# A vision tower's choice of features: one stage for 64 images, or two groups of 32 images inside the two loops

### What is the reference?

```python
def _L0_tok_ref(x, w_proj, b_proj, ln_gamma, ln_beta):
    ...
    h = jnp.einsum('bnd,de->bne', p, w_proj) + b_proj
    return _layernorm(h, ln_gamma, ln_beta)
...
def _L0_ffn_ref(x, w1, w2, w_mfc, w_proj):
    ...
    K = 4 * N_EMBD
    def _topk_mask(ck, k):
        probs = jax.nn.softmax(ck, axis=-1)
        _, idx = jax.lax.top_k(probs, k)
        b = jnp.arange(probs.shape[0])[:, None]
        return jnp.zeros_like(probs).at[b, idx].set(1.0)
    pooled = x.mean(axis=1)
    ck = jax.nn.relu(pooled @ w1.T) @ w2.T
    mask = _topk_mask(ck, K)
    h = jnp.einsum('btd,fd->btf', x, w_mfc) * mask[:, None, :]
    h = jax.nn.relu(h)
    out = jnp.einsum('btf,ef->bte', h, w_proj)
    return out
h = _L0_tok_ref(x, ...)
h = h + _L0_attn_ref(_layernorm(h, axis=-1), ...)
h = h + _L0_ffn_ref(_layernorm(h, axis=-1), ...)
```

### Which lines change?

The images fall into two groups of 32. An image's scores now lie in four partitions of 768 columns (`FQ`), and one choice serves 32 images. The functions of the choice are cut into 30 parts, `choose(group, part)`, which the loops call one per step: group 0's in the first loop from step 40 on (`SELECT_FROM`), group 1's in the second loop's steps 0 to 29. In a round VectorE and ScalarE count for one trial bound each; the search has 9 rounds for the high and 11 for the low half.

The sums no longer stay in SBUF: SyncE's queue stores each image's (`keep_fresh`) to a DRAM tensor, `stream`, and the second loop loads it back (`load_back`) into a ring of 8 images, `h1`. The copy of the sums on GpSimd is gone. Images are loaded into three buffers in place of two, the first loop has a lag of 9 steps in place of 8, and several parts of it move by one step. The weight table is written in 24 pieces of 128 rows in place of 32 of 96, from two buffers. The pooled sums have moved from the projection's PSUM bank to the transposes'.

```diff
-    NCH = FH // P
-    NG = 2 * NCH
+    GROUPS = 2
+    GB = B // GROUPS
+    QUARTERS = P // GB
+    FQ = F // QUARTERS
+    NCH = FQ // P
+    NG = QUARTERS * NCH
     ROW = 4 * E
-    CHUNK = 2 * F // B
+    CHUNK = P
...
     UN = 4
     BANK = 512
-    TRIALS = 4
-    ROUNDS = 7
+    TRIALS = 2
     COUNTED = TRIALS // 2
-    assert N % 2 == 0 and K % (P * LO // 32) == 0 and B % UN == 0 and 2 * B == P and HALF <= P
+    HIGH_ROUNDS, LOW_ROUNDS = 9, 11
+    ROUNDS = HIGH_ROUNDS + LOW_ROUNDS
+    FARTHEST = 88.0
+    XBUF = 3
+    HRING = 8
+    FRING = 3
+    SPAN = FQ // 2
+    assert N % 2 == 0 and K % (P * LO // 32) == 0 and B % UN == 0 and GB * QUARTERS == P and HALF <= P
     table = nc.dram_tensor("ffn_table", (F, ROW), F16, kind="Internal").ap()
+    stream = nc.dram_tensor("stream", (B, HALF, 2 * E), F32, kind="Internal").ap()
     tok_rows = w_tok.rearrange("(r j) e -> r j e", j=PATCH)
     out_rows = out.rearrange("b (h t) e -> b t h e", h=2)
...
...
-        resid = sb("resid", [P, 2 * B, E])
...
+        h1 = sb("h1", [P, HRING, 2, E])
...
-        LAG1 = 8
+        LAG1 = 9
         LAG2 = 4
-        def over_images(eng, unroll, lag, body, after=None):
...
+            def keep_fresh(m):
+                sp.wait_ge(resid_ready, m + 1)
+                sp.dma_start(stream[m, :, :], summed(m).rearrange("p h e -> p (h e)")).then_inc(fresh_kept[m % FRING], 16)
+            def step1(m):
+                move_planes(m)
+                if m + XBUF < B:
+                    load_x(m + XBUF)
+                if 0 <= m - TAB_FROM - 4 < CHUNKS:
+                    store_tab(m - TAB_FROM - 4)
+                if 0 <= m - TAB_FROM < CHUNKS:
+                    load_tab(m - TAB_FROM)
+                if m >= LAG1:
+                    keep_fresh(m - LAG1)
+            for m in range(B):
+                step1(m)
+            for m in range(B - LAG1, B):
+                keep_fresh(m)
+            def load_back(m):
+                r = m % HRING
+                at_least(sp, final_ready, m - HRING + 1)
+                sp.dma_start(h1[0:HALF, r, :, :].rearrange("p h e -> p (h e)"), stream[m, :, :]).then_inc(back_in[r], 16)
+            def store(m):
+                f = m % FRING
                 sp.wait_ge(final_ready, m + 1)
-                sp.dma_start(out_rows[bass.ds(m, 1), :, :, :].rearrange("b t h e -> (b t) h e"),
-                             fresh[0:HALF, p, :, :]).then_inc(stored[p], 16)
-            with sp.Fori(0, B // 2) as i:
-                for p in range(2):
-                    store(2 * i + p, p)
-            for p in range(2):
-                sp.wait_ge(stored[p], 16 * (B // 2))
+                sp.dma_start(out_rows[m:m + 1, :, :, :].rearrange("b t h e -> (b t) h e"),
+                             summed(m)).then_inc(stored[f], 16)
+            sp.wait_ge(resid_ready, B)
+            for f in range(FRING):
+                sp.wait_ge(fresh_kept[f], 16 * len(range(f, B, FRING)))
+            for m in range(HRING - 1):
+                load_back(m)
+            for m in range(B):
+                store(m)
+                if m + HRING - 1 < B:
+                    load_back(m + HRING - 1)
+            for f in range(FRING):
...
                 at_least(pool, h1_ready, m)
...
+            def step1(n, on):
+                if on(-1):
+                    low_x(n + 1)
                 if on(6):
                     sum_products(n - 6)
+                if on(2):
+                    affine(n - 2)
+                if on(6):
                     denominators(n - 6)
...
+            low_x(0)
+            over_images(6, step1, after={1: affine_weights})
...
+            def count_signs(g, r):
+                act.wait_ge(trial_ready, g * (ROUNDS + 2) + r + (1 if r < HIGH_ROUNDS else 2))
+                nc.scalar.activation(signs, key, ACT.Sign, bias=trials[:, 1:2], scale=-1.0,
+                                     accum_out=counts[:, 1:2]).then_inc(count_act, 1)
...
+            def choose(g, k):
+                if 4 <= k < 4 + HIGH_ROUNDS:
+                    count_signs(g, k - 4)
+                if k == 4 + HIGH_ROUNDS:
+                    sum_exponents(g)
+                if k == 5 + HIGH_ROUNDS:
+                    log_of_sum(g)
+                if 5 + HIGH_ROUNDS <= k < 5 + ROUNDS:
+                    count_signs(g, k - 5)
             act.wait_ge(wtok_landed, 16 * N_WTOK)
...
+            def step1(n, on):
+                choose(0, n - SELECT_FROM - 1)
+                if on(-2):
+                    high_x(n + 2)
+                if 0 <= n - TAB_FROM - 1 < CHUNKS:
+                    high_tab(n - TAB_FROM - 1)
                 if on(6):
-                    attention_sums(n - 6, p)
-                if p == 1 and on(3):
-                    high_tab(i - 1)
-                if on(2) or on(8):
-                    sqrt_of_var(n - 1)
+                    attention_sums(n - 6, n % 2)
+                if on(1) or on(8):
+                    sqrt_of_var(n)
                 if on(4):
-                    normalise_h1(n - 4, n - 1)
+                    copy_hnT(n - 4)
                 if on(6):
                     attention_roots(n - 6)
...
+            over_images(LAG1, step1, after={0: high_wq, 2: copy_w2T})
...
+            def step2(n, on):
                 if on(4):
                     relu(n - 4)
                 if on(3):
                     copy_fnT(n - 3)
+                choose(1, n)
+                if on(3):
                     copy_wT(n - 3)
-            over_images(act, UN, LAG2, step2)
...
-            def add_attention(m, p):
+            def add_attention(m):
                 dve.wait_ge(proj_done, m + 1)
-                dve.wait_ge(hn_ready, m + 1)
-                at_least(dve, pool_done, m - 1)
-                at_least(dve, fresh_copied, m - 1)
-                nc.vector.tensor_tensor(fresh[0:HALF, p, :, :],
+                at_least(dve, pool_done, m - FRING + 1)
+                at_least(dve, fresh_kept[m % FRING], 16 * (m // FRING))
+                nc.vector.tensor_tensor(summed(m),
...
+            def count_below(g, r):
+                dve.wait_ge(trial_ready, g * (ROUNDS + 2) + r + (1 if r < HIGH_ROUNDS else 2))
+                nc.vector.tensor_scalar(unread[0], key, trials[:, 0:1], 0.0, ALU.is_lt, ALU.add,
+                                        accum_out=counts[:, 0:1]).then_inc(count_ready, 1)
+            def narrow(g, r):
+                starts = 1 if r < HIGH_ROUNDS else 2
+                turn = r + LOW_ROUNDS - HIGH_ROUNDS if r < HIGH_ROUNDS else r - HIGH_ROUNDS
+                rounds = g * ROUNDS + r
+                dve.wait_ge(bound_ready, g * (ROUNDS + 2) + r + starts)
                 nc.vector.tensor_scalar(
                     next_trials[:, :], offsets[:, turn + 1, :],
                     bound[:, :], None, ALU.add).then_inc(next_ready, 1)
-                dve.wait_ge(total_done, r + 1)
-                nc.vector.scalar_tensor_tensor(out=kept[:, :], in0=ps[:, CROSS, 0:TRIALS], scalar=1.0,
+                dve.wait_ge(total_done, rounds + 1)
+                nc.vector.scalar_tensor_tensor(out=kept[:, :], in0=cross(0, TRIALS), scalar=1.0,
                                                in1=limits[:, :], op0=ALU.mult, op1=ALU.is_lt,
                                                accum_out=steps_up[:, :]).then_inc(kept_ready, 1)
-                dve.wait_ge(kept_ready, r + 1)
-                dve.wait_ge(next_ready, r + 1)
+                dve.wait_ge(kept_ready, rounds + 1)
+                dve.wait_ge(next_ready, rounds + 1)
                 size = step_size[:, turn:turn + 1]
                 nc.vector.scalar_tensor_tensor(out=trials[:, :], in0=size.to_broadcast([P, TRIALS]),
                                                scalar=steps_up[:, :], in1=next_trials[:, :], op0=ALU.mult,
@@ -1015,89 +1024,145 @@
                 nc.vector.scalar_tensor_tensor(out=bound[:, :], in0=size, scalar=steps_up[:, :], in1=bound[:, :],
                                                op0=ALU.mult, op1=ALU.add).then_inc(bound_ready, 1)
-            def start_search():
-                nc.vector.memset(bound[:, :], 0.0).then_inc(bound_ready, 1)
-                nc.vector.tensor_copy(trials[:, :], offsets[:, 0, :]).then_inc(trial_ready, 1)
-            dve.wait_ge(consts_set, 1)
-            start_search()
-            for r in range(ROUNDS):
-                search_round(r, r, 1)
...
+            def tie_counts(g):
+                dve.wait_ge(bound_ready, (g + 1) * (ROUNDS + 2))
+                dve.wait_ge(count_act, (g + 1) * ROUNDS)
+                then(nc.vector.tensor_copy(bound_low[:, :], bound[:, :]))
+                then(nc.vector.tensor_scalar(kth_bits[:, :], bound_high[:, :], 16, None, ALU.logical_shift_left))
+                then(nc.vector.tensor_tensor(kth_bits[:, :], kth_bits[:, :], bound_low[:, :], ALU.bitwise_or))
+                kth = kth_bits[:, :].bitcast(F32)
+                dve.wait_ge(log_sum_ready, g + 1)
```

(231 more changed lines are left out.)

634 lines of the change are left out of this document (250 added, 384 removed).

### What does the profiler show before the change?

The page is one execution under the profiler, slowest core; times in us unless marked ns, Lnnn a source line. Parts: engine busy times, 40 slices in busy tenths (PEclk is TensorE's granted clock), DMA queues, the critical chain, the costliest instruction groups (busy, mean ns, idle before and its releaser), DMA issues.

```text
span 1279.1 us, 35708 instructions
## 1 busy us (share of the span) xinstructions
PE 1080.9 (85%) x12640; PEld 1008.6 (79%) x12640; DVE 958.3 (75%) x3118; ACT 781.5 (61%) x2300; POOL 806.4 (63%) x953
## 2 busy tenths in 40 slices
PE   0689999999999999997731139999999999999998
PEld 0588888888888888886611139999999999899998
DVE  2457887777787778777468977877878778787784
ACT  2367777777777777775337415555555555555554
POOL 3457777777777777773100047777777777777773
PEclk9889999999999999998655559999999999999999
DMA  6786777777777677740000025555555555555553
GB/s 132 174 189 161 176 186 171 172 185 175 172 174 187 169 175 185 175 129 7 1 1 1 0 65 165 167 168 171 166 169 167 169 167 170 172 163 169 168 168 112
DMA packets 167749, 185.25 MB, mean 145 GB/s; under 512 B 30795, under 2 KB 149046, under 8 KB 167574
## 3 DMA queue, kind: packets, MB, share of 16 engines
q1 hardware_dynamic: 142998, 107.47, 34.9%
q0 software_dynamic: 24576, 75.52, 20.3%
HBM read 158.93 MB, written 14.35 MB: 135 GB/s over the span
## 4 chain that ended last, share of the span: by engine, by line
issue 26%; POOL 25%; PE 14%; DVE 13%; ACT 10%; DMA 6%; SPq 3%; DVEq 0%; ACTq 0%; POOLq 0%
POOL arena L560 24%; DMA arena<-ffn_table,index 5%; DVE stats L793 3%; PE ps L1265 2%; PE ps L1228 2%; PE ps L1266 2%; SPq L405 1%; ACT hn L586 1%; PE ps L1231 1%; DVE fresh L865 1%; DVE tab_rows L917 1%; PE ps L1229 1%; PE ps L1230 1%; PE ps L1233 1%; DVE mv L804 1%
## 5 line engine op out<-in xcount | busy, mean ns | idle before, releaser
L560 POOL DMA_INDIRECT arena<-ffn_table,index x384 | 395.8, 1031 | 228.2 <-issue 222.1
L504 POOL TENSOR_TENSOR work<-arena,work 128x1568 f16<-128x1568 f32 x64 | 203.6, 3181 | 98.1 <-ACT work L595 98.1
L749 ACT ACTIVATE work<-ps 128x392 f16<-128x392 f32 x192 | 95.5, 497 | 191.7 <-PE ps L1234 151.1
L1428 PE MATMUL ps<-arena,work 128*98 128x192 f16 x768 | 189.4, 247 | 10.7 <-DVE work L1149 9.1
L1208 PE MATMUL ps<-wtok_h,work 128*98 128x192 f16 x768 | 192.6, 251 | 0.0
L1210 PE MATMUL ps<-wtok_h,work 128*98 128x192 f16 x768 | 192.6, 251 | 0.0
L1209 PE MATMUL ps<-wtok_l,work 128*98 128x192 f16 x768 | 192.6, 251 | 0.0
L1430 PE MATMUL ps<-arena,work 128*98 128x192 f16 x768 | 188.9, 246 | 0.0
L1429 PE MATMUL ps<-arena,work 128*98 128x192 f16 x768 | 188.9, 246 | 0.0
L741 ACT ACTIVATE work<-ps 128x768 f16<-128x768 f16 x192 | 148.7, 809 | 28.1 <-PE ps L1401 25.8
L1127 DVE TENSOR_TENSOR index<-groups_f,ps 32x6 uint32<-32x6 f32 x256 | 38.8, 151 | 101.4 <-DMA arena<-ffn_table,index 98.5
(11 more groups left out here) (229 smaller groups left out, 3607.4 us busy)
## 6 DMA issues: line engine op xcount, KB each, us to landing
arena<-in_x_dram SPq DMA_DIRECT2D x384, 196.0 KB, 3.9
work<-work SPq DMA_DIRECT2D x192, 49.0 KB, 2.0
out_dram<-fresh SPq DMA_DIRECT2D x64, 147.0 KB
arena<-ffn_table,index POOLq DMA_INDIRECT x384
ffn_table<-tab_rows SPq DMA_DIRECT2D x32, 144.0 KB, 4.2
wm_in<-in_L_ffn_w_mfc_dram SPq DMA_DIRECT2D x32, 72.0 KB, 3.4
wf_a<-in_L_ffn_w_proj_dram SPq DMA_DIRECT2D x32, 48.0 KB, 3.2
wf_b<-in_L_ffn_w_proj_dram SPq DMA_DIRECT2D x32, 24.0 KB, 3.1
```

What stands on the lines that cost most here:

```text
L504: pool.tensor_tensor(x_l[0:KX, p, :, :, :], by_pairs(p), x_h[0:KX, p, :, :, :], ALU.subtract).then_inc(x_l_ready, 1)
L560: pool.indirect_dma_start(gathered[g][:, s, :], None, table, bass.IndirectOffsetOnAxis(index[g % 2][:, s:s + 1], 0)).then_inc(rows_in[g], 16)
L1428: nc.tensor.matmul(o, hid_h[:, s, half], w_high, start=(s == 0), stop=False)
```

### What were the times without the change?

| what | before |
|---|---|
| median of 3 runs | 1282.36 us (1281.81 to 1283.94) |
| the profiled execution | 1280.94 us, its span 1279.1 us |
| TensorE busy | 1080.9 us, 85% of the span |
| VectorE busy | 958.3 us, 75% |
| ScalarE busy | 781.5 us, 61% |
| GpSimd busy | 806.4 us, 63% |
| moved by DMA | 185.25 MB |

### Faster or slower?

Slower: a run takes 19.4% more time than it did.

The kernel became slower: 1529.41 us (1528.95 to 1532.64, 4 runs) against 1282.09 us (1280.12 to 1283.94), a ratio of 1.1935 with a 95% interval of 1.191 to 1.1959. The profiled execution took 1532.64 us, its span is 1530.8 us.

What follows compares the result with a forecast made beforehand. TensorE was taken to set the pace in both loops, with the choice of features alone between them. 1282 - 105 + 35 - 10 = 1202 us, between 1165 and 1245.

Steps and rivals of the forecast that it cites:

- the step that priced the first loop: First loop: the choice costs VectorE 50 us per group against about 56 us idle; 15 to 20 us would show.
- VectorE's 54 idle us of 260: First loop before the change: VectorE's idle time, taken as room for one group's choice, 50 us of VectorE work.
- The gain: Between the loops: 110 us of choice running alone leaves, about 5 us of drain is added, so about 105 us go.
- The choice's price: Both loops: of each group's 50 us of VectorE work, 15 to 20 us show, 35 us together.
- The 10 us that were to come back: Whole kernel: some 10 us return because TensorE's clock falls for a shorter time and images are loaded three deep.
- The DMA traffic hides: Both loops: the stream's 19 MB go through DMA queues 0.73 and 0.59 busy and should hide.
- The way to a slower kernel: Both loops: if every round showed in full, 124 us against 105, about 1300 us; chance of slower 0.07.

### Why was the prediction wrong?

The prediction was 1202 us, between 1165 and 1245, with 0.91 for faster; measured were 1529.41 us. Its gain was there. What failed was the step that priced the first loop: it added up VectorE's new work, compared it with VectorE's idle time, and let 15 to 20 us show in each loop. The first loop got 325 us longer, more than half of it by a ring of waits, which a sum of busy times does not hold.

- **The main cause: the weight table's two buffers and the place of their stores in SyncE's order close a ring of waits.** ScalarE fills a buffer only when the store of the piece two before has landed. The change has SyncE issue that store one step later in its order than the step in which ScalarE asks for it, behind the step before, in which a load waits for VectorE's part of the same table, and behind the nine DMAs of an image. So one turn of ScalarE, VectorE, SyncE and DMA is needed per step: 19.9 us for each of the first 21 steps, against 8.6 us before. With nothing altered but the stores issued two steps earlier, the kernel took 1347.35 instead of 1529.41 us: 182 of the 247 us lost. In the kernel before, a piece came only every second step, and its store stood ahead of the next piece's loads in SyncE's order. The prediction did not speak of the table at all, and so put its price at nothing, though both halves of the ring stand in the change: two buffers and a store four steps behind its load. No busy share could show it: in these steps no engine is busy for more than 63% of the time.

- **The second cause: a small VectorE instruction that meets GpSimd's long subtraction ends only when the subtraction does.** In the new order of the step the layer norm's 98x6 product and its 98x4 copy come beside GpSimd's 3.2 us instruction; where one of the two began inside that instruction, as 55 of 129 did from 100 us on, it ended within 0.04 us of it. The two together took VectorE 182 us in the first loop, against 43 us before, when none of them began inside it from 100 us on. The prediction took VectorE's 54 idle us of 260 as room for the choice; the change filled this room with waiting that the profile counts as busy. With the early store and the subtraction cut into four instructions, the same work and a little more GpSimd time, the two took 49 us and the kernel 1255.72 us, 92 us less than with the early store alone, and 2.2% less than before the change (ratio 0.9778, 0.9754 to 0.9802). TensorE's granted clock rose too, from a mean of 0.940 to 0.968; how much of the 92 us came by way of it is not shown. The Trainium skill bears on this on its page SBUF — State Buffer, section Who interferes with whom: "A DVE instruction with two SBUF inputs contends with a GpSimd instruction that reads SBUF". The traces agree: the product reads two SBUF tensors and took up to 2.92 us beside the subtraction, while the reciprocal of one tensor in front of it, of the same size, averaged 175 ns. Of copies the same section says that they can be held up too, in some of VectorE's modes; no run here shows in which mode the 98x4 copy ran.

- **The gain: about right.** The prediction let 110 us of a choice that ran alone go, and 5 us come for reading the stream back. The gap from the end of the first loop to the first result of the second went from 136 to 39 us: 97 us against the forecast 105.

- **The choice's price: too small.** 35 us were forecast for both groups. In the second loop, where neither cause above is at work, it cost about 24 us: that loop got so much longer, 22 us of it before its 28th image was done, while the choice ran. In the first, with the table's stores two steps earlier and the subtraction in four pieces, the steps with a part of the choice took 11.0 us against 8.2 without; over the 17 steps measured that is 48 us. So 70 us or so, twice the forecast. The counts themselves cost what they should, 1.0 us for 768 columns.

- **The 10 us that were to come back: not seen.** The prediction let TensorE's clock fall for a shorter time, and images loaded three deep help. In the changed kernel the granted clock fell for longer: its mean was 0.876 over the span against 0.932 before, and 0.70 from 200 to 300 us, where the steps take 19.9 us. What the three buffers are worth, no run shows.

- **What is left without the two causes.** With the early store and the subtraction in four pieces, the first loop was 50 us longer than before the change, the gap 97 us shorter and the second loop 19 us longer. So the two loops cost 69 us, where the prediction's terms for them, 35 and -10, came to 25; with the 8 us that the gap gave less than forecast, that is nearly the whole distance from 1202 to 1255.72 us.

- **The DMA traffic hides, as forecast, as far as the runs show.** With the early store and the subtraction in four pieces, the first loop's steps with neither table nor choice took 8.2 us with the stream's stores in them, and the second loop's steps behind the choice 7.9 us with its loads in them, against 8.6 us (with a piece of the table every second step) and 8.0 us before the change. With the stream's stores taken off SyncE's queue and the ring left in, the kernel took 1531.15 us, no less than with them, but there the ring set the pace.

- **The way to a slower kernel was named wrongly.** The prediction's 1300 us came from rounds of the choice that show in full. The largest loss lies in steps that hold no choice at all: those with the table, which are over before the choice begins.

Open is what holds the steps with the table at 9.6 us where those with neither take 8.2, once both causes are out of the way. SyncE issues 14 DMAs in such a step, and the issuing takes it about 9 us; that this is the bound was not tried.

### What carries over to other kernels?

Where a change moves a store or a buffer in a software pipeline, write down for each wait which step of which engine must release it, and follow it round: if a turn comes back one step later, its full latency is the length of every step, and no sum of busy times will tell. Before work is put into an engine's idle time, look at what its short instructions will stand beside; a small VectorE operation can cost as much as the GpSimd instruction next to it, and cutting the long one in pieces gives most of it back. When a stretch is slow and no engine is busy, read the waits first, and look for the line of each engine that waits the same time in each step.

### What did the runs show of the hardware?

A copy of 98x4 elements took 0.15 us alone and up to 2.9 us beside a GpSimd instruction of 3.2 us over two SBUF tensors; with GpSimd instructions of 0.93 us it took at most 0.78 us from 100 us on, and the 98x6 product at most 0.85 us. These waits are counted as VectorE's busy time, so a VectorE that was shown as busy for 44 of 50 us had room: with GpSimd's instruction in four pieces, the same steps went from 10.0 to 8.2 us. The reciprocal of 98x6 elements was never held up (171 to 192 ns), not even where it began just after the subtraction had.
